# A two-dimensional LSTM on one core: x normalised by ScalarE, and h added to x in DRAM by one accumulating DMA per eight diagonals

### What is the reference?

```python
# layer 0: a gated long convolution; layer 1: a 2-D LSTM over the 128 x 128 grid, both on group-normalised x
x = x + _L0_conv_ref(_gn(x), A_kernel, B_kernel, gate_A_kernel, gate_B_kernel, W_out, b_out, 8)
x = x + _L1_conv_ref(_gn(x), wf0, uf0, bf0, wf1, uf1, bf1, wi, ui, bi, wo, uo, bo, wc, uc, bc)

# layer 1, one cell: p* are the projections of the normalised x; h_u, c_u come from above, h_l, c_l from the left
f0 = sigmoid(pf0 + h_u @ uf0)
f1 = sigmoid(pf1 + h_l @ uf1)
hsum = h_u + h_l
it = sigmoid(pi + hsum @ ui)
ot = sigmoid(po + hsum @ uo)
cp = tanh(pc + hsum @ uc)
c = f0 * c_u + f1 * c_l + it * cp
h = ot * tanh(c)
```

### Which lines change?

Stage 2 writes x2 of three batches straight into the output tensor, whose layout in DRAM is now (channel, batch, row, column); at the start of stage 3 SyncE stores the fourth batch there too. Blocks of x2 are loaded into three buffers and normalised in place by ScalarE, one batch at a time, at the second to fifth diagonal of the block before. VectorE writes h into one of two buffers that hold eight diagonals. After the last diagonal of a block GpSimd's queue issues one DMA that adds the whole buffer, 4 batches x 8 rows x 128 columns per partition, to the output in DRAM; the columns of the other turn of the grid hold zeros, which GpSimd clears by a memset once a block in the second half. VectorE waits for that DMA when it takes the same buffer again, two blocks later.

```diff
+            pool.tensor_tensor(ln[:, 0, :], ln[:, 0, :], ln[:, 1, :], ALU.mult).then_inc(ln_ready, 1)
...
-                    act.dma_start(x2_skewed[:, b, r0:r1, :].rearrange("c r i -> c (r i)"),
+                    act.dma_start(out[:, b, r0:r1, :].rearrange("c r i -> c (r i)"),
                                   skewed[image][:, r0 * HW:r1 * HW]).then_inc(stored[image], 16)
...
-X2_SLOTS = 2
-NORM_ROW = 3
+X2_SLOTS = 3
+H_SLOTS = 2
+NORM_ROW = 1
...
-        x2 = [sb(f"x2_{s}", [P, ROWS, B, HW]) for s in range(X2_SLOTS)]
-        xhat = [sb(f"xhat{s}", [P, ROWS, B, HW]) for s in range(2)]
+        xhat = [sb(f"xhat{s}", [P, ROWS, B, HW]) for s in range(X2_SLOTS)]
+        h_rows = [sb(f"h_rows{s}", [P, B, ROWS, HW]) for s in range(H_SLOTS)]
...
-        h = [sb(f"h{s}", [P, B, HW + 2]) for s in range(2)]
...
         @block.sync
...
-                    sp.wait_ge(out_stored[s], 16 * ROWS * (blk // X2_SLOTS))
+                    sp.wait_ge(x_lo_ready, last_of_block(blk - X2_SLOTS) + 1)
+                if blk >= HW // ROWS:
+                    turned = blk - HW // ROWS
+                    sp.wait_ge(h_added[turned % H_SLOTS], 16 * (turned // H_SLOTS + 1))
...
-            for blk, (d0, rows) in enumerate(blocks):
-                for d in range(d0, d0 + rows):
-                    i0, n = diagonal(d)
-                    sp.wait_ge(out_added, last_step_of[d] + 1)
...
-                        sp.dma_start(out[:, d % HW, :, i0:i0 + n], x2[blk % X2_SLOTS][:, d - d0, :, i0:i0 + n]
-                                     ).then_inc(out_stored[blk % X2_SLOTS], 16)
...
+            for q in range(4):
+                r0, r1 = q * HW // 4, (q + 1) * HW // 4
+                sp.dma_start(out[:, B - 1, r0:r1, :].rearrange("c r i -> c (r i)"), x2_last[:, r0 * HW:r1 * HW]
+                             ).then_inc(x2_stored, 16)
+            for blk in range(2, len(blocks)):
+                load(blk)
 
         @block.gpsimd
         def _(pool):
-            def normalise(blk):
...
-                for b in range(B):
-                    op = pool.tensor_scalar(xhat[blk % 2][:, 0:rows, b, c0:c1], x2[blk % X2_SLOTS][:, 0:rows, b, c0:c1],
-                                            ln[:, 0, b:b + 1], ln[:, 1, b:b + 1], ALU.add, ALU.mult)
...
-            for k, (d, b0, b1) in enumerate(steps):
...
-                pool.wait_ge(h_done, H_STEP * k + H_OUT)
-                pool.tensor_tensor(x, x, h[d % 2][:, b0:b1, 1 + i0:1 + i0 + n], ALU.add).then_inc(out_added, 1)
+            def clear_left(blk):
...
+                pool.memset(h_rows[s][:, :, :, i0:i1], 0.0).then_inc(h_cleared, 1)
+
+            def add_rows(blk):
...
+                pool.wait_ge(h_done, H_STEP * last_of_block(blk) + H_OUT)
+                if blk == 0:
+                    pool.wait_ge(x2_stored, 64)
...
+                pool.dma_start(out[:, :, r0:r0 + rows, :].rearrange("c b r i -> c b (r i)"),
+                               h_rows[s][:, :, 0:rows].rearrange("p b r i -> p b (r i)"), accum_op=ALU.add
+                               ).then_inc(h_added[s], 16)
...
         @block.scalar
         def _(act):
+            def normalise(blk, b):
...
+                act.wait_ge(x2_loaded[s], 16 * B * (blk // X2_SLOTS + 1))
+                x = xhat[s][:, 0:rows, b, c0:c1]
+                act.activation(x, x, ACT.Identity, bias=ln[:, 0, b:b + 1], scale=ln[:, 1, b:b + 1]
+                               ).then_inc(xhat_ready, 1)
...
                 if k + AHEAD < len(steps):
                     x_high(k + AHEAD)
+                blk, row = divmod(d, ROWS)
+                if b0 == 0 and 0 <= row - NORM_ROW < B and blk + 1 < len(blocks):
+                    normalise(blk + 1, row - NORM_ROW)
                 act.wait_ge(cell_done, C_STEP * k + C_CELL)
...
-                if d >= 2:
-                    dve.wait_ge(out_added, last_step_of[d - 2] + 1)
-                dve.tensor_tensor(h[d % 2][:, b0:b1, here], packed(gates[k % 2][:, 3], k), packed(tanh_c[k % 2], k),
+                blk, row = divmod(d, ROWS)
+                if row == 0 and b0 == 0:
+                    if blk >= H_SLOTS:
+                        dve.wait_ge(h_added[blk % H_SLOTS], 16 * (blk // H_SLOTS))
+                    if blk >= HW // ROWS:
+                        dve.wait_ge(h_cleared, blk - HW // ROWS + 1)
+                dve.tensor_tensor(h_here(k), packed(gates[k % 2][:, 3], k), packed(tanh_c[k % 2], k),
                                   ALU.mult).then_inc(h_done, 1)
```

More of the change, by code:

```diff
@@ L464, in corner_phases, with stage2 @@
     return th, row, 1, 0, HALO, NT - 1
-def stage2(nc, keep, ln, conv, stats, x_res, w_out, b_out, group_mean, x2_skewed, x2_last):
+def stage2(nc, keep, ln, conv, stats, x_res, w_out, b_out, group_mean, out, x2_last):
     with ExitStack() as ctx:
@@ L603, in _ @@
             pool.wait_ge(ln_ready, 1)
+            pool.tensor_tensor(ln[:, 0, :], ln[:, 0, :], ln[:, 1, :], ALU.mult).then_inc(ln_ready, 1)
+            pool.wait_ge(ln_ready, 2)
         @block.scalar
@@ L757, in lstm_steps, with stage3 @@
     return steps, before
-def stage3(nc, prepared, ln, x2_skewed, x2_last, out):
+def stage3(nc, prepared, ln, x2_last, out):
     steps, before = lstm_steps()
@@ L797, in stage3 @@
         x2_loaded = [sem(f"x2_loaded{s}") for s in range(X2_SLOTS)]
-        out_stored = [sem(f"out_stored{s}") for s in range(X2_SLOTS)]
+        x2_stored = sem("x2_stored")
+        h_added = [sem(f"h_added{s}") for s in range(H_SLOTS)]
+        h_cleared = sem("h_cleared")
         xhat_ready = sem("xhat_ready")
@@ L806, in stage3 @@
         sums_done = sem("sums_done")
-        out_added = sem("out_added")
         A_STEP, A_SIG, A_CAND, A_TANH = 3, 1, 2, 3
@@ L829, in x_row @@
             i0, n = diagonal(d)
-            return xhat[d // ROWS % 2][:, d % ROWS, b0:b1, i0:i0 + n]
+            return xhat[d // ROWS % X2_SLOTS][:, d % ROWS, b0:b1, i0:i0 + n]
         def x_half(k, half):
@@ L857, in span, with h_here, last_of_block @@
             return d0 - (HW - 1), HW
+        def h_here(k):
+            d, b0, b1 = steps[k]
+            i0, n = diagonal(d)
+            return h_rows[d // ROWS % H_SLOTS][:, b0:b1, d % ROWS, i0:i0 + n]
+        def last_of_block(blk):
+            d0, rows = blocks[blk]
+            return last_step_of[d0 + rows - 1]
         @block.sync
@@ L865, in load @@
                 if blk >= X2_SLOTS:
-                    sp.wait_ge(out_stored[s], 16 * ROWS * (blk // X2_SLOTS))
+                    sp.wait_ge(x_lo_ready, last_of_block(blk - X2_SLOTS) + 1)
+                if blk >= HW // ROWS:
+                    turned = blk - HW // ROWS
+                    sp.wait_ge(h_added[turned % H_SLOTS], 16 * (turned // H_SLOTS + 1))
                 r0 = d0 % HW
                 for b in range(B - 1):
-                    sp.dma_start(x2[s][:, 0:rows, b, c0:c1], x2_skewed[:, b, r0:r0 + rows, c0:c1]
+                    sp.dma_start(xhat[s][:, 0:rows, b, c0:c1], out[:, b, r0:r0 + rows, c0:c1]
@@ L871, in load @@
                                  ).then_inc(x2_loaded[s], 16)
                 last = x2_last[:, r0 * HW:(r0 + rows) * HW].rearrange("p (r i) -> p r i", i=HW)
-                sp.dma_start(x2[s][:, 0:rows, B - 1, c0:c1], last[:, :, c0:c1]).then_inc(x2_loaded[s], 16)
+                sp.dma_start(xhat[s][:, 0:rows, B - 1, c0:c1], last[:, :, c0:c1]).then_inc(x2_loaded[s], 16)
             load(0)
             load(1)
-            for blk, (d0, rows) in enumerate(blocks):
-                for d in range(d0, d0 + rows):
-                    i0, n = diagonal(d)
-                    sp.wait_ge(out_added, last_step_of[d] + 1)
-                    with nc.allow_non_contiguous_dma(reason="the first and last diagonals are one cell"):
-                        sp.dma_start(out[:, d % HW, :, i0:i0 + n], x2[blk % X2_SLOTS][:, d - d0, :, i0:i0 + n]
-                                     ).then_inc(out_stored[blk % X2_SLOTS], 16)
-                if blk + X2_SLOTS < len(blocks):
-                    load(blk + X2_SLOTS)
@@ L886, in _ @@
-            for s in range(X2_SLOTS):
-                stores = sum(rows for blk, (_, rows) in enumerate(blocks) if blk % X2_SLOTS == s)
-                sp.wait_ge(out_stored[s], 16 * stores)
+            for q in range(4):
[4 more added lines that the diff above has]
+                load(blk)
@@ L890, in _ @@
         @block.gpsimd
         def _(pool):
-            def normalise(blk):
+            def clear_left(blk):
                 d0, rows = blocks[blk]
[L894 to L898, removed]
-                for b in range(B):
-                    op = pool.tensor_scalar(xhat[blk % 2][:, 0:rows, b, c0:c1], x2[blk % X2_SLOTS][:, 0:rows, b, c0:c1],
-                                            ln[:, 0, b:b + 1], ln[:, 1, b:b + 1], ALU.add, ALU.mult)
-                op.then_inc(xhat_ready, 1)
@@ L904, in _ @@
-            normalise(0)
-            for k, (d, b0, b1) in enumerate(steps):
[L906 to L910, removed]
```

(53 more changed lines are left out.)

### What does the profiler show before the change?

The page is one execution under the profiler, slowest core; times in us unless marked ns, Lnnn a source line. Parts: engine busy times, 40 slices in busy tenths (PEclk is TensorE's granted clock), DMA queues, the critical chain, the costliest instruction groups (busy, mean ns, idle before and its releaser), DMA issues.

```text
span 2279.3 us, 52220 instructions
## 1 busy us (share of the span) xinstructions
PE 1853.6 (81%) x20315; PEld 1357.7 (60%) x20315; DVE 1913.7 (84%) x5255; ACT 1062.7 (47%) x2249; POOL 599.6 (26%) x954
## 2 busy tenths in 40 slices
PE   6998859996555544789998888999898888899876
PEld 3443324442111112678987787877788777799875
DVE  4879757886878877788889999999999999988886
ACT  2755636676000001555554555544454555555554
POOL 3434323342111111222223222122222222222221
PEclk9999979998877776799999999999999999999995
DMA  7666555662798893333242222221222222221221
GB/s 301 253 232 253 217 198 208 248 237 92 261 350 302 306 350 64 30 46 59 49 75 55 57 61 66 66 68 28 67 63 59 58 54 53 47 63 41 45 31 12
DMA packets 331270, 292.10 MB, mean 128 GB/s; under 512 B 267280, under 2 KB 304400, under 8 KB 325392
## 3 DMA queue, kind: packets, MB, share of 16 engines
q1 hardware_dynamic: 329296, 263.62, 38.3%
q10 hardware_dynamic: 1728, 25.17, 2.6%
HBM read 187.63 MB, written 92.28 MB: 123 GB/s over the span
## 4 chain that ended last, share of the span: by engine, by line
DVE 47%; ACT 7%; PE 3%; issue 3%; DMA 0%; POOL 0%; SPq 0%; POOLq 0%; ACTq 0%
DVE h_split L1056 9%; DVE kept L1015 7%; DVE cell L1033 7%; DVE h L1043 7%; ACT tanh_c L992 7%; DVE h_split L1047 6%; DVE kept_sum L1020 5%; DVE new L1026 5%; PE gates_ps L922 3%; DVE hsum L1066 3%; ACT gates L984 1%; PE gates_ps L929 0%; DMA x<-skewed_last 0%; SPq L870 0%; POOL xhat L900 0%
## 5 line engine op out<-in xcount | busy, mean ns | idle before, releaser
L922 PE MATMUL gates_ps<-h_split,gate_w_split 128*128 128x28 f16 (+46 forms) x7422 | 455.3, 210 | 108.5 <-DVE h_split L1047 102.9
L922 PE MATMUL gates_ps<-x_split,gate_w_split 128*128 128x26 f16 (+48 forms) x7350 | 533.7, 224 | 2.1 <-DVE x_split L999 2.1
L912 POOL TENSOR_TENSOR x<-x,h 128x36 f32<-128x36 f32 (+31 forms) x490 | 238.9, 488 | 1020.2 <-DVE h L1043 1020.2
L236 PE MATMUL conv_ps<-x_in,toep 128*128 128x512 f32 x1024 | 468.1, 612 | 21.8 <-POOL x_in L211 21.8
L922 PEld LDWEIGHTS gates_ps<-x_split,gate_w_split 128*128 128x128 f16 x7350 | 464.5, 99 | 10.4 <-DVE x_split L999 2.2
L922 PEld LDWEIGHTS gates_ps<-h_split,gate_w_split 128*128 128x128 f16 x7422 | 368.3, 98 | 155.8 <-DVE h_split L1047 132.8
L992 ACT ACTIVATE tanh_c<-cell 128x36 f32<-128x36 f32 (+31 forms) x490 | 155.0, 316 | 621.3 <-DVE cell L1033 619.0
L984 ACT ACTIVATE gates<-gates_ps,ps_scale 128x144 f32<-128x144 f32 (+31 forms) x490 | 338.8, 691 | 41.2 <-PE gates_ps L922 39.8
L236 PEld LDWEIGHTS conv_ps<-x_in,toep 128*128 128x128 f32 x1024 | 194.0, 194 | 248.0 <-issue 225.6
L922 PE MATMUL gates_ps<-hsum,gate_w_split 128*128 128x154 f16 (+60 forms) x2169 | 224.4, 249 | 64.6 <-DVE hsum L1066 64.3
L571 PE MATMUL y_ps<-h_in,w_plain 128*128 128x512 f32 x256 | 167.8, 765 | 129.0 <-POOL h_in L600 58.9
(11 more groups left out here) (100 smaller groups left out, 1967.9 us busy)
## 6 DMA issues: line engine op xcount, KB each, us to landing
x_in<-x_tiles SPq DMA_DIRECT2D x32, 2312.0 KB, 8.8
conv_scratch<-soft SPq DMA_DIRECT2D x32, 1024.0 KB, 6.0
h_in<-conv_scratch SPq DMA_DIRECT2D x64, 512.0 KB, 3.7
xr_in<-x_res SPq DMA_DIRECT2D x64, 512.0 KB, 4.4
toep<-toeplitz SPq DMA_DIRECT2D x32, 512.0 KB, 9.9
x_scratch<-skewed ACTq DMA_DIRECT2D x8, 2048.0 KB, 17.3
x_scratch<-skewed_last ACTq DMA_DIRECT2D x4, 2048.0 KB, 18.0
x<-x_scratch SPq DMA_DIRECT2D x3, 512.0 KB, 6.0
```

What stands on the lines that cost most here:

```text
L236: mm = pe.matmul(conv_ps[m % CONV_RING][:, bb * TILES:(bb + 2) * TILES], toep[g % SLOTS][:, c, right, :], rhs, start=(right == 0), stop=(r ...
L912: pool.tensor_tensor(x, x, h[d % 2][:, b0:b1, 1 + i0:1 + i0 + n], ALU.add).then_inc(out_added, 1)
L922: return pe.matmul(gate_ps[g], w_split[:, w_half, part, GATES.index(g), :], rhs, start=start, stop=stop, skip_group_check=True)
```

### What were the times without the change?

| what | value |
|---|---|
| time, median of 3 runs (lowest to highest) | 2285.28 us (2283.82 to 2285.35) |
| profiled execution, its time and its span | 2281.12 us, 2279.3 us |
| busy over the span: PE, DVE, ACT, POOL | 81%, 84%, 47%, 26% |
| recurrence: first product of x to the end | 894 to 2279 us |
| chain that ended last, share of the span | DVE 47%, ACT 7%, PE 3% |
| GpSimd's add of h to x, L912 | 490 times, 488 ns each |
| ScalarE's idle time before tanh of the cell, L992 | 621.3 us over 490 steps |
| bytes moved by the queue of SyncE's and ScalarE's DMAs | 263.62 MB |

### What did the forecast say?

VectorE was taken to set the recurrence's pace, with TensorE second. Gains of 110 us (50 adds, 40 VectorE's waits, 20 TensorE) less costs of 30 (20 end, 10 narrow blocks) gave 2,203 us, range 2,160 to 2,255.

### Faster or slower?

Run time went down by 4.0%.

| | before | changed |
|---|---|---|
| time, median (lowest to highest) | 2284.55 us (2278.32 to 2285.35) | 2191.27 us (2189.43 to 2194.63) |
| ratio, 95% interval | | 0.9599 (0.9578 to 0.962) |
| span of the profiled execution | 2279.3 us | 2190.6 us |
| busy: PE, DVE, ACT, POOL | 81, 84, 47, 26% | 83, 82, 53, 13% |

What follows compares the result with a forecast made beforehand.

Steps and rivals of the forecast that it cites:

- a gain of 110 us: In the recurrence: 50 us from the adds, 40 from VectorE's waits beside GpSimd's normalisation, 20 from TensorE at half pace.
- The mechanism: In the recurrence VectorE sets the pace, TensorE comes second; the change takes GpSimd's work away from beside VectorE.
- The adds: Subtraction at L1056, beside GpSimd adding h to x: 469 ns against 306, 433 times, some 70 us, taken as 50.
- That cut: In the widest steps TensorE allows only part of the adds' 70 us, so 50 were taken.
- the 3.6 us: Wide diagonals: TensorE needs about 3.6 us for one step's 34 products, just under steps of 3.7 to 3.9 us.
- The normalisation: Moved off GpSimd: three VectorE operations cost 2.2 us per wide block, 40 us over 31 blocks; TensorE 20 us more.
- The costs: New way of storing h: 20 us at the end and 10 us for narrow blocks, 30 in all.
- The end: After the last h: the last accumulating DMA, nearly 2 MB, adds 20 us; a plain 2 MB store took 18.
- Narrow blocks: Narrow blocks: their 20 us may be too short for their DMA, 10 us added.
- The feared slow accumulation: 32 accumulating DMAs at 50 us each would fill 1,600 us after the first 893, about 2,490 us; slower had 0.12.

### Why was the prediction right?

I had foreseen 2,203 us by a gain of 110 us and costs of 30; the kernel takes 2191.27 us, 0.9599 (0.9578 to 0.962) of the time before. The mechanism held. That the forecast came within 12 us was luck in part: the terms were off by up to 18 us each, some up and some down.

**The main cause, shown.** The recurrence is a chain of VectorE's operations, and GpSimd's instructions made them wait. With GpSimd adding private tiles in the changed kernel, as wide as the adds it was rid of, the kernel took 2258.91 us; with private tiles normalised, 2240.8; with both, 2306.9, against 2191.27. Nothing else read those tiles, so neither data nor semaphores carried the delay, but for some 2 us in narrow blocks, where the private adds make GpSimd late with clearing h's buffer. The gross gain is thus some 116 us: 68 from the adds, 50 from the normalisation. From the other side, the kernel before with nothing but its normalisation moved to ScalarE took 2228.79 us, 52.8 less than the 2281.6 that the kernel before took beside it. The stores and the waits are no part of the gain: with the adds on GpSimd and the normalisation on ScalarE, the 56 steps up to the widest diagonal with over 100 cells took 214.3 us with the new way of storing and 214.4 with the old.

The Trainium skill says, in "SBUF — State Buffer", section "SBUF: two separate sides", that GpSimd and VectorE share a pair of ports under an exclusive lock, held for a whole instruction, by a VectorE operation with two SBUF inputs among others, if the GpSimd operation reads SBUF. The traces agree: beside a side add that ends at 1506.72 us the subtraction of 240 columns ends 0.27 us later and takes 0.74 us, where without a neighbour it takes about 0.4.

**The adds: right, but taken too small.** I read 469 ns against 306 for two equal subtractions, hence 70 us, and then cut it to 50, since TensorE's 34 products of 3.6 us would hold the widest steps. That cut was the step that failed. On the diagonals of 124 to 128 cells the side adds lengthen the step from 3.73 to 4.08 us, 0.35, and the subtraction from 0.42 to 0.78, just as much. Over all 490 steps they add 64.1 us, and the subtractions take 67 longer.

TensorE had more room than the 3.6 us say. They were scaled up from the 1.58 us that fifteen products of 218 columns take, but the next products begin before those 1.58 us are over. In the changed kernel:

```profile
1395.04 1.58 PE L939 MATMUL gates_ps<-x_split,gate_w_split 128*128 128x218 f16 x15
1396.45 0.73 PE L939 MATMUL gates_ps<-h_split,gate_w_split 128*128 128x218 f16 x6
...
1398.44 1.58 PE L939 MATMUL gates_ps<-x_split,gate_w_split 128*128 128x218 f16 x15
```

From start to start fifteen products take 1.41 us, so 34 take about 3.2, and the whole step takes 3.40, less than the 3.6 that TensorE was said to need. With the adds on GpSimd a step of this width took 3.70. TensorE did come closer: from 1500 to 1600 us it is busy throughout in the changed kernel, and its share of the chain of waits rose from 3 to 9%. But it swallowed hardly any of the adds' price.

**The normalisation: right, a little too large.** I took 60 us, 40 for VectorE's waits and 20 for TensorE at the lower of its two clock levels, 1.2 GHz, after it had stood idle; the two runs say 50 to 53. That its clock falls in the wake of GpSimd's work is seen: in the kernel before, TensorE stands idle for 2.34 us at 1421 to 1424 us, and from 1426 to 1430 us the granted clock is 0.50 of full speed. From 1300 to 1500 us its mean is 0.96 before, and 1.00 with the normalisation alone moved.

Both terms were mis-sized, as the step times of these two kernels show. In a wide block four operations of VectorE wait, not the three that I counted, some 3.0 us in all instead of 2.2: at 108 cells the two steps beside GpSimd's normalisation take 5.18 and 5.12 us, where they take 3.67 without it. The slow TensorE lengthens a later step by 1.5 to 1.7 us in only three blocks, those with the diagonals of 105 to 128 cells before the turn, and by 0.3 us at most elsewhere. That is 5 to 7 us of the 55 by which the two kernels differ from first to last h, not 20; the rest, nearly 50, lies in the two steps in which VectorE waits, not 40.

**ScalarE had the time, as foreseen.** A normalisation of 960 elements takes 1.19 us there and 0.35 us of its wait for the cell are still left.

**The costs: 30 foreseen, 25 to 30 measured, but divided otherwise.** With all of GpSimd's work put back beside the new way of storing, the kernel is 25 us slower than the one before (2306.9 against 2281.6). A second pair has the adds on GpSimd and the normalisation on ScalarE in both kernels: 2258.91 us with the new way of storing, 2228.79 with the old, 30.1 apart. In the traces of this pair 8.1 us of it lie before the first h, 11.4 between the first and the last, and 11.0 behind the last.
- The end: I took 20 us from a plain store of 2 MB that landed in 18. The last accumulating DMA landed in 12.7 us, and the end grew by 11.0. The chain of waits of the changed kernel ends so (start us, us):

```profile
2176.30 0.18 DVE h_rows L1079
2176.48 0.69 issue
2177.17 1.23 POOL out L920
```

After that, to the end at 2190.6, only the DMA runs.
- The start: 7.9 us that were in no term of mine. VectorE clears the two large buffers of h before its first step, 8.5 us with the idle time ahead of each:

```profile
893.82 3.47 DVE L1034 MEMSET h_rows<- 128x4096 f32 x1 [0.80 <-issue]
898.09 3.47 DVE L1034 MEMSET h_rows<- 128x4096 f32 x1 [0.80 <-issue]
```

- Narrow blocks: I took 10 us, since I feared that their 20 us were too short for a DMA. The size was about right, the reason wrong: the DMA lands in 14.3 us, and VectorE's multiplication for h never waits for it in the list of waits. What it waits for is GpSimd, which first issues the DMA of the block before and then clears the left columns:

```profile
2076.49 1.21 POOL L920 DMA_DIRECT2D out<-h_rows  x1 [28.13 <-DVE h_split L1083]
...
2077.13 1.29 POOL L908 MEMSET h_rows<- 128x736 f32 x1
...
2078.54 0.22 DVE L1079 TENSOR_TENSOR h_rows<-gates,tanh_c 128x62 f32<-128x62 f32 x1 [1.01 <-POOL h_rows L908]
```

Wide steps hide this, short ones don't: the first steps of the seven blocks from diagonal 192 on are 0.25 to 1.24 us longer than their neighbours, 5.0 us in sum. Some steps around diagonals 20 to 29 and 234 to 243 are up to 1 us longer too. In four of them TensorE stands idle for 0.6 to 1.1 us, waiting for nothing that the profile shows ("issue"), as here at diagonal 234; why stays open.

```profile
2113.43 0.54 PE L939 MATMUL gates_ps<-h_split,gate_w_split 128*128 128x42 f16 x15 [1.12 <-issue]
```

**The feared slow accumulation** (50 us per DMA, 2,490 us in all) did not come about; 14.3 us for 2 MB, read and added to DRAM, leave the queue idle most of the time.

### What carries over to other kernels?

Where VectorE is the chain, look at how long its equal operations take with and without GpSimd busy beside them; the difference, times their number, is what moving GpSimd's work to an idle ScalarE or to a DMA's accumulation gives. Here it came to 137 ns per add and 3 to 5 us per wide block's normalisation. Cut such a gain for the next engine only if the trace shows that engine without gaps already at the old pace, and take that engine's time from the start of one group of its instructions to the start of the next. And cost the whole of the new way: the clearing of its buffers, the last DMA behind the last result, and what GpSimd still does between the two.

### What did the runs show of the hardware?

- A GpSimd instruction delays VectorE even where they share no tile: a subtraction of 240 columns took 0.74 us beside a private add, about 0.4 alone. An operation with one input waits too: the conversion of 216 columns of h from fp32 to fp16 took 1.11 us beside GpSimd's normalisation, and that of 214 columns 0.27 just before it. The delay seems to go both ways, though no run isolates this: the first of four equal normalisations of 960 elements took 1.91 us while VectorE had two operations in a row beside it, the last 1.26.

```profile
1417.59 1.91 POOL L900 TENSOR_SCALAR xhat<-x,ln 128x960 f32<-128x960 f32 x1
```

```profile
1422.40 1.26 POOL L900 TENSOR_SCALAR xhat<-x,ln 128x960 f32<-128x960 f32 x1
```

- An accumulating DMA of 2 MB into DRAM landed in 14.3 us, where plain stores of 2 MB in the same run took 15.7 and 18.2 us in busier stretches; adding on the way cost nothing that these runs show.
- The delays of two kinds of work on GpSimd add up within a few us: 67.6 and 49.5 us alone, 115.6 together; from first to last h, 64.1, 49.1 and 119.4.
